# Two row blocks as one group in a fused graph kernel: grouping, late loads, written orders and a two-matmul turn with sums

## The chip, the cores and the metric

The kernel runs on all 8 cores of one Trainium2 chip, one batch element to a core, with no exchange between cores. The metric is the device time in microseconds of the slowest core. TensorE is called PE below, VectorE DVE, ScalarE ACT, GpSimd POOL and SyncE SP.

## The reference, cut to what matters

Per batch element x is 2048 x 64 and W (`adj`) is 2048 x 2048, all in float32:

```python
# layer 1
Ws  = 0.5 * (W + W.T)
K   = Ws * sigmoid(U @ U.T)                      # U: 2048 x 16
d   = rsqrt(max(K.sum(-1), 1e-12))
x   = layernorm(x + w_scale * (K * d[:, None] * d[None, :]) @ x)
# layer 2
A   = W + eye(2048)
out = (A @ x) / A.sum(-1, keepdims=True)
x   = layernorm(x + where(isnan(out), 0, out))
```

K is symmetric, so that only its upper triangle is computed and the rest is turned (transposed) from it.

## The kernel before, in words

The 2048 rows are 16 blocks of 128. W comes from memory already transposed, as v_sb, in 16.8 MB of loads; the matrix is cut into chunks of 4 blocks (512 columns) and the rows into groups (GROUPS, L20): rows 0 and 1 are a group each, and all the others go in pairs, 9 groups in all. A tile (group, chunk) is loaded whole: its row part and the mirror image below the diagonal (row_part, col_part, L71 to L79; the list LOADS is built at L108 to L123). SP issues the loads one after the other in this order (L967 to L980), with x in three parts between them.

A strip is one row block times one chunk on or right of the diagonal, 40 in all. For each one PE turns up to four 128 x 128 blocks of v_sb into a PSUM bank (strip, L554), DVE adds the straight blocks (L792), PE forms the logits of U @ U.T (gate, L569, or L566 as two matmuls of 64 columns each where the step follows a product), ACT takes the sigmoid (L667), and DVE multiplies both into K and sums the row (k, L804). For the strips of LOADED_GROUPS (L151) in the last chunk W itself is loaded a second time in its own orientation (load_w, L962 to L965), so that PE turns nothing; those of the last two rows of chunks (LATE_TILES) are loaded only after all products of rows 4 to 7 with column pair 0 are done (L983), since their place is in use until then.

The part of K below the diagonal is turned by PE (turn for two groups, L594; own for the one block inside a group, L587) and copied by ACT with a row sum, one copy for each target row (L678, L688). Six PSUM banks go round among strips, gates and turns: each must be emptied by its reader before it is used again. A row's degree (L817) gives d on POOL (L922, L924), the scaled row z (L927), and 32 products (L576): row m times one of two column pairs, each product two halves of 64 output partitions. Strips, gates, turns and products are mixed in one order for each engine that is written out by hand (L196 to L239).

Then the sums are turned back (y, L604), layer 1 is normed in parts on DVE, and layer 2 multiplies by A (layer, L617), with a column of ones for the denominator. Layer 2's output goes in four pieces (PIECES, L317): one of four, one of two and two of one block. A piece is copied by ACT (L700), turned by PE (out, L627), and normed by DVE (dve_ln2, L856 to L885): reciprocal of the denominator, the last channel as minus the sum of the 63 others, quotient, the sum with x, mean and variance, then the root on ACT, the scale on DVE (L893) and the store.

Of the kernel before, what the change touches and what calls it, by code (L numbers as in the profile page):

```python
# [5 lines left out]
ALU = mybir.AluOpType  # L6
# [13 lines left out]
GROUPS = [(0, 1), (1, 2)] + [(m, m + 2) for m in range(2, NB, 2)]  # L20
# [18 lines left out]
def chunk_of(m):  # L39
    return m // G  # L40
# [84 lines left out]
X_PARTS, X_GROUPS = [(0, 4), (4, 8), (8, NB)], (0, 2, 4)  # L125
# [25 lines left out]
LOADED_GROUPS, LOADED_COLS = (6, 7), NC_ - 1  # L151
# [6 lines left out]
DIAGONAL_FIRST = [min(n for n in TURNED_STRIPS if chunk_of(STRIPS[n][0]) == c == STRIPS[n][1]) for c in range(NC_)]  # L158
# [12 lines left out]
def straight_slot(m, c):  # L171
# [25 lines left out]
    move0 stat0 move3 move1 strip0 move2 gate0 gate1 strip1 gate2 gate3 gate4 stat1 strip2 gate5 turn0.2 gate6  # L197
    gate7 strip3 gate8 gate9 turn0.1 strip4 gate10 gate11 stat2 strip5 gate12 gate13 gate14 turn1.2 strip6
    prod0.1 turn0.8 turn0.5 stat3 gate15 strip7 gate16 turn0.6 gate17 gate18 strip8 prod0.0 turn0.7 gate19
    gate20 turn0.3 strip9 strip10 prod1.0 strip11 gate21 own2 turn1.4 gate22 strip12 prod1.1 turn1.6 gate23  # L200
    strip13 gate24 turn1.5 gate25 turn1.7 strip14 turn1.3 gate26 turn0.4 gate27 strip15 turn1.8 gate28 strip16
    strip17 gate29 prod2.1 prod2.0 prod3.0 turn2.3 strip18 gate30 strip19 turn3.4 prod3.1 strip20 own3 turn2.8
    turn2.4 turn2.7 strip21 gate31 turn2.6 strip22 turn2.5 strip23 prod4.0 strip24 own4 strip25 prod4.1 prod5.1
    strip26 gate32 turn3.6 turn3.5 strip27 prod5.0 turn3.8 turn3.7 strip28 strip29 prod6.1 gate33 prod7.1
    turn4.7 own5 strip30 turn4.5 turn4.6 strip31 turn5.6 gate34 strip32 strip33 prod6.0 gate35 prod8.0 prod8.1
    prod7.0 prod9.0 own6 turn4.8 turn5.8 gate36 turn5.7 turn6.7 gate37 strip38 prod10.0 gate38 prod9.1 prod10.1
    gate39 own7 turn6.8 turn7.8 strip39 own8 prod11.1 prod12.0 prod11.0 prod13.0 prod14.0 prod15.0 prod12.1 y0.0
    y0.1 prod15.1 prod13.1 prod14.1 layer0.0 layer1.0 y1.0 y1.1 layer2.0 layer3.0 layer0.1 layer1.1 layer4.0
    layer5.0 layer2.1 layer6.0 layer7.0 layer8.0 layer9.0 layer10.0 layer11.0 layer12.0 layer13.0 layer14.0
    layer15.0 layer3.1 layer4.1 layer5.1 out0 layer6.1 layer7.1 layer8.1 layer9.1 layer10.1 layer11.1 layer12.1  # L210
    layer13.1 layer14.1 layer15.1 layer0.2 layer1.2 layer2.2 layer3.2 out1 layer4.2 layer5.2 layer6.2 layer7.2
    layer8.2 layer9.2 layer10.2 layer11.2 layer12.2 layer13.2 layer14.2 layer15.2 layer0.3 layer1.3 layer2.3
    layer3.3 layer4.3 layer5.3 out2 layer6.3 layer7.3 layer8.3 layer9.3 layer10.3 layer11.3 layer12.3 layer13.3
    layer14.3 layer15.3 out3
"""
ACT_ORDER = """
    stack1 gate0 gate1 gate2 gate3 gate4 gate5 turn0.2 gate6 gate7 gate8 turn0.1 gate9 gate10 gate11 gate12
    gate13 turn1.2 gate14 turn0.8 turn0.5 gate15 gate16 turn0.6 gate17 gate18 gate19 turn0.7 gate20 turn0.3
    gate21 gate22 own2 turn1.4 gate23 turn1.6 gate24 gate25 turn1.5 turn1.7 turn1.3 gate26 turn0.4 gate27
    turn1.8 gate28 turn2.3 gate29 gate30 turn3.4 own3 turn2.8 turn2.4 turn2.7 turn2.6 gate31 turn2.5 own4  # L220
    turn3.6 turn3.5 gate32 turn3.8 turn3.7 gate33 turn4.7 own5 turn4.5 turn4.6 gate34 turn5.6 gate35 own6
    turn4.8 turn5.8 gate36 gate37 turn5.7 gate38 turn6.7 own7 turn6.8 gate39 turn7.8 own8 y0.0 y0.1 y1.0 y1.1
# [6 lines left out]
    strip21 k21 strip22 k22 strip23 degree5 k23 strip24 strip25 k24 k25 strip26 k26 degree6 strip27 k27 degree7
    strip28 k28 strip29 k29 strip30 k30 degree8 strip31 k31 strip32 degree9 strip33 k32 strip34 k33 k34 strip35  # L230
    degree10 k35 degree11 strip36 strip37 k36 k37 degree12 strip38 k38 degree13 strip39 k39 degree14 degree15
    center0 scale0 center1 scale1 center2 center3 scale2 scale3 center4 scale4 center5 center6 scale5 center7
    scale6 scale7 norm0 last0 norm1 last1 norm2 last2 norm3 last3
# [98 lines left out]
def build(nc, x, v_in, w_in, u, w_scale, out):  # L332
    with ExitStack() as ctx:
        def sb(name, shape, dt=F32):
            return ctx.enter_context(nc.sbuf_tensor(name, shape, dt))
# [4 lines left out]
        def sem(name):  # L340
            return ctx.enter_context(nc.semaphore(name))
# [6 lines left out]
        ones = sb("ones", [P, 32])  # L348
        row_parts = sb("row_parts", [P, NB, SLOTS])
# [87 lines left out]
        std2_ready = sem("std2_ready")  # L437
        rstd2_ready = sem("rstd2_ready")
# [417 lines left out]
        def dve_ln2(v, n):  # L856
            piece = PIECES[n]
            pair, q0, q1 = piece
            t, sq = of_piece(t2, piece), of_piece(sq2, piece)
            yn = yn2_bank[n][:, 0:(q1 - q0) * P].rearrange("p (n c) -> p n c", c=C)  # L860
            first, end = 2 * (pair * G + q0), 2 * (pair * G + q1)
            done = sum(ln2_steps(p) for p in PIECES[:n])
            v.wait_ge(yn2_ready, n + 1)
# [8 lines left out]

            v.wait_ge(ln2_step, done + 4)
# [22 lines left out]
        def dve_program(v):  # L896
            dve_setup(v)
            for kind, what in DVE_STEPS:
                if kind == "strip":
                    dve_s(v, *what)  # L900
                elif kind == "k":
                    dve_k(v, *what)
                elif kind == "degree":
                    dve_degree(v, *what)
                elif kind in ("move", "stat"):
                    dve_split(v, kind, *what)
                elif kind == "center":
# [137 lines left out]
```

## Time and profile before

| | |
|---|---|
| time, median of 3 runs | 118.11 us (117.93 to 118.4) |
| the profiled execution's own time | 117.82 us |
| its span (first to last instruction of the slowest core) | 116.1 us |
| cores, shortest and longest span | 114.9 and 116.1 us |
| busy: PE, DVE, ACT, POOL | 90%, 73%, 46%, 27% of the span |
| DMA | 19.68 MB, mean 170 GB/s |

The slices of the page (40 of 2.9 us each; a digit is the busy share in tenths, GB/s what the DMA engines moved) show the shape of the run:

```profile
PE   5945879999979999999999999999999999999910
DVE  1599999869998498976899095127787801999982
ACT  5363798887790869265591878022400002010110
DMA  1999899999999999999981500500000000002100
GB/s 61 186 241 293 222 343 313 342 359 308 289 347 285 304 341 340 301 303 347 332 292 69 181 0 0 181 6 0 0 0 3 0 6 0 0 0 92 49 23 23
```

The load fills the first 21 slices, PE has gaps in the first 12 and none from there to the last but two.

### The profile page before, as it was taken

To read this page: it belongs to the slowest core of one execution; us is meant where nothing else is said; L and a number is where in the kernel's file an instruction comes from. 1 tells how busy PE (TensorE), PEld (TensorE's weight loads), DVE (VectorE), ACT (ScalarE), POOL (GpSimd) and SP (SyncE) were. 2 spreads that over 40 slices of the span, in tenths; PEclk is the share of its full clock that TensorE was granted. 3 is DMA by queue.
4 is the path that set the end of the run, shared out by engine and by line. 5 is a ranking of instruction groups with operands and counts; after the bars stand their busy time and mean duration, and the time that the engine had idled before them with its cause. 6 is when DMAs were issued, how large, how long until landed. Compare 5 with 4: busy or idle time off the path is not lost.

```text
span 116.1 us, 2437 instructions; the slowest of 8 cores (114.9 to 116.1 us)
## 1 busy us (share of the span) xinstructions
PE 104.4 (90%) x795; PEld 64.4 (56%) x795; DVE 84.5 (73%) x306; ACT 53.8 (46%) x218; POOL 31.0 (27%) x79
## 2 busy tenths in 40 slices
PE   5945879999979999999999999999999999999910
PEld 4732544745653776467752835333566666679800
DVE  1599999869998498976899095127787801999982
ACT  5363798887790869265591878022400002010110
POOL 2000004030045006617248637814424400000000
PEclk9999999999999999999999999999999999999995
DMA  1999899999999999999981500500000000002100
GB/s 61 186 241 293 222 343 313 342 359 308 289 347 285 304 341 340 301 303 347 332 292 69 181 0 0 181 6 0 0 0 3 0 6 0 0 0 92 49 23 23
DMA packets 8220, 19.68 MB, mean 170 GB/s; under 512 B 1040, under 2 KB 2320, under 8 KB 8208
## 3 DMA queue, kind: packets, MB, share of 16 engines
q1 hardware_dynamic: 8064, 19.47, 53.7%
q8 instruction: 6, 0.10, 0.3%
q10 hardware_dynamic: 144, 0.07, 0.2%
q14 instruction: 6, 0.05, 0.1%
HBM read 19.01 MB, written 0.52 MB: 168 GB/s over the span
## 4 chain that ended last, share of the span: by engine, by line
PE 66%; DMA 15%; SPq 13%; DVE 2%; issue 1%; ACT 0%; DVEq 0%
PE acc L576 22%; PE acc L617 18%; DMA v_sb<-in_v 15%; SPq L972 12%; PE banks L594 8%; PE banks L554 7%; PE banks L617 6%; PE banks L627 1%; PE banks L569 1%; SPq L979 1%; PE banks L604 1%; PE banks L587 1%; PE banks L566 0%; SPq L968 0%; DVE k_sb L880 0%
## 5 line engine op out<-in xcount | busy, mean ns | idle before, releaser
L576 PE MATMUL acc<-k_sb,z_sb 128*64 128x512 f32 x128 | 30.9, 603 | 0.0
L688 ACT ACTIVATE k_sb<-banks 128x256 f32<-128x256 f32 (+1 forms) x71 | 23.9, 362 | 5.8 <-PE banks L594 5.5
L792 DVE TENSOR_TENSOR banks<-v_sb,banks 128x512 f32<-128x512 f32 (+3 forms) x36 | 21.7, 607 | 6.4 <-PE banks L554 6.1
L667 ACT ACTIVATE k_sb<-banks 128x512 f32<-128x512 f32 (+3 forms) x36 | 18.2, 549 | 9.6 <-PE banks L569 5.6
L804 DVE SCALAR_TENSOR_TENSOR k_sb<-banks,k_sb 128x512 f32<-128x512 f32 (+3 forms) x36 | 21.6, 604 | 1.1 <-ACT k_sb L667 0.2
L617 PE MATMUL acc<-v_sb,u_both 128*64 128x256 f32 (+1 forms) x184 | 21.4, 390 | 0.0
L554 PE MATMUL banks<-ident,v_sb 128*128 128x128 f32 x121 | 18.9, 277 | 0.7 <-DMA v_sb<-in_v 0.6
L594 PE MATMUL banks<-ident,k_sb 128*128 128x128 f32 x113 | 17.2, 276 | 0.3 <-DVE k_sb L804 0.3
L617 PEld LDWEIGHTS acc<-v_sb,u_both 128*64 128x64 f32 x184 | 12.9, 137 | 7.7 <-issue 0.9
L554 PEld LDWEIGHTS banks<-ident,v_sb 128*128 128x128 f32 x121 | 13.8, 140 | 5.8 <-DMA v_sb<-in_v 2.4
L594 PEld LDWEIGHTS banks<-ident,k_sb 128*128 128x128 f32 x113 | 13.0, 141 | 6.6 <-DVE k_sb L804 5.4
L688 ACT ACTIVATION_READ_ACCUMULATOR k_sb<-banks 128x1 f32 x71 | 16.1, 230 | 0.0
L922 POOL TENSOR_SCALAR d_sb<-deg 128x1 f32<-128x1 f32 x16 | 3.5, 219 | 44.1 <-DVE deg L817 44.0
L576 PEld LDWEIGHTS acc<-k_sb,z_sb 128*64 128x64 f32 x128 | 7.8, 136 | 12.0 <-issue 9.3
L569 PE MATMUL banks<-u_both 128*128 128x512 bf16 (+3 forms) x36 | 11.5, 357 | 2.2 <-DVE u_both L811 1.7
L924 POOL TENSOR_TENSOR d_sb<-d_sb,minus_half 128x1 f32<-128x1 f32 x16 | 9.1, 569 | 1.3
L933 POOL TENSOR_TENSOR v_sb<-v_sb,ident 128x128 f32<-128x128 f32 x16 | 7.9, 504 | 2.4 <-DVE k_sb L792 1.2
L941 POOL TENSOR_TENSOR rstd<-var,minus_half 128x2 f32<-128x2 f32 x8 | 5.5, 693 | 10.7 <-DVE var L844 10.7
L711 ACT ACTIVATE std<-k_sb,eps_ln 128x2 f32<-128x2 f32 (+2 forms) x4 | 1.2, 297 | 14.6 <-DVE k_sb L883 14.6
L617 PE MATMUL banks<-v_sb,u_both 128*64 128x128 f32 x128 | 7.6, 274 | 0.0
L700 ACT ACTIVATE k_sb<-acc 128x512 f32<-128x512 f32 (+1 forms) x2 | 1.0, 480 | 13.7 <-PE acc L617 13.7
L617 PEld LDWEIGHTS banks<-v_sb,u_both 128*64 128x64 f32 x128 | 7.0, 137 | 0.4 <-issue 0.2
(66 smaller groups left out, 96.0 us busy)
## 6 DMA issues: line engine op xcount, KB each, us to landing
v_sb<-in_v SPq DMA_DIRECT2D x21, 512.0 KB, 16.2
v_sb<-in_v SPq DMA_DIRECT2D x20, 256.0 KB, 8.5
k_sb<-in_w SPq DMA_DIRECT2D x2, 512.0 KB, 10.7
k_sb<-in_x SPq DMA_DIRECT2D x1, 512.0 KB, 3.5
v_sb<-in_v SPq DMA_DIRECT2D x2, 128.0 KB, 6.4
z_sb<-in_x SPq DMA_DIRECT2D x2, 128.0 KB, 11.3
z_sb<-in_x SPq DMA_DIRECT2D x1, 256.0 KB, 19.0
out_x<-k_sb SPq DMA_DIRECT2D x1, 256.0 KB, 4.0
```

The lines of the kernel that those rows point to most:

```text
L554: t = pe.transpose(bank[:, q * P:(q + 1) * P], v_block(strip_first(m, c) + q, m), ident[:, :])
L569: mm = pe.matmul(bank, u_stat[:, m * P:(m + 1) * P], moving, start=True, stop=True)
L576: mm = pe.matmul(acc[C * h:C * (h + 1), pair, :], z_sb[:, place(m), :], k_row(m, 2 * pair + h), start=(m == 0), stop=True, skip_group_chec ...
L594: t = pe.transpose(bank[:, at:at + P], block_of_k(r, q), ident[:, :])
L617: mm = pe.matmul(y2_bank[n][C * h:C * (h + 1), at:at + (end - q) * P], z1[:, place(m), 0:C], v_two(m, q + h * G, end + h * G), start=(m == ...
L667: act.activation(strip(m, c), bank, ACT.Sigmoid).then_inc(gate_ready, 1)
L688: act.activation(dst, src, ACT.Copy, accum_out=row_parts[:, place(q), turned_slot(g):turned_slot(g) + 1]).then_inc(kt_kept, 1)
L792: v.tensor_tensor(out, rows, other, ALU.add).then_inc(s_ready, 1)
L804: v.scalar_tensor_tensor(out=dst, in0=both, scalar=0.5, in1=factor, op0=ALU.mult, op1=ALU.mult, accum_out=row_parts[:, place(m), slot:slot ...
L924: g.tensor_tensor(d, d, minus_half[:, at:at + 1], ALU.pow).then_inc(z_step, 1)
L933: g.tensor_tensor(block, block, ident[:, :], ALU.add).then_inc(diag_added, 1)
L972: sp.dma_start(dst, src).then_inc(tile_in[t], 16)
```

## The change

GROUPS is now eight pairs, so rows 0 and 1 are one group with one set of tiles. Columns 0 and 1 lose their own layout below the diagonal. LOADED_GROUPS, by new numbers, are 5, 6 and 7: the last diagonal tile (rows 14 and 15) joins those loaded a second time, late, with only its two columns of blocks (load_w). For the two pieces of one block, out is no transpose any more but two matmuls against a 128 x 130 matrix (turner: twice 64 columns of the identity and a column with minus the sum of 63), so that the last channel comes from PE; turner is made on DVE after the last scale of layer 1. The last piece is normed by steps that are issued for one half of the 128 channels after the other. All four orders are new.

```diff
-GROUPS = [(0, 1), (1, 2)] + [(m, m + 2) for m in range(2, NB, 2)]
+GROUPS = [(m, m + 2) for m in range(0, NB, 2)]
-        if j == 0 and b < 2:
-            at = first * G + b * rows + a - first
-        else:
-            at = first * G + b // 2 * 2 * rows + (a - first) * 2 + b % 2
+        at = first * G + b // 2 * 2 * rows + (a - first) * 2 + b % 2
-X_PARTS, X_GROUPS = [(0, 4), (4, 8), (8, NB)], (0, 2, 4)
+X_PARTS, X_GROUPS = [(0, 4), (4, 8), (8, NB)], (0, 1, 3)
-LOADED_GROUPS, LOADED_COLS = (6, 7), NC_ - 1
+LOADED_GROUPS, LOADED_COLS = (5, 6, 7), NC_ - 1
 PE_ORDER, before:
-    move0 stat0 move3 move1 strip0 move2 gate0 gate1 strip1 gate2 gate3 gate4 stat1 strip2 gate5 turn0.2 gate6
-    gate7 strip3 gate8 gate9 turn0.1 strip4 gate10 gate11 stat2 strip5 gate12 gate13 gate14 turn1.2 strip6
...
-    prod7.0 prod9.0 own6 turn4.8 turn5.8 gate36 turn5.7 turn6.7 gate37 strip38 prod10.0 gate38 prod9.1 prod10.1
-    gate39 own7 turn6.8 turn7.8 strip39 own8 prod11.1 prod12.0 prod11.0 prod13.0 prod14.0 prod15.0 prod12.1 y0.0
 PE_ORDER, after:
+    move0 stat0 move3 strip0 move1 gate0 move2 gate1 strip1 gate2 gate3 strip2 gate4 gate5 gate6 own0 strip3
+    gate7 gate8 strip4 gate9 gate10 gate11 strip5 stat1 gate12 turn0.1 gate13 strip6 gate14 gate15 gate16 stat2
+    gate17 strip7 gate18 gate19 strip8 stat3 strip9 prod0.0 prod0.1 strip10 gate20 own1 gate21 strip11 prod1.1
...
+    prod6.0 prod7.0 gate34 gate35 prod8.1 prod8.0 turn3.5 own5 turn4.6 gate36 turn5.6 turn5.7 turn4.7 prod9.1
+    prod10.0 gate37 gate38 prod9.0 prod10.1 own6 gate39 turn6.7 own7 prod11.1 prod12.0 prod11.0 prod13.0
 pe_y2_turned:
+            if n in SUMMED:
+                pe_wait(pe, turner_made, 5)
+                for h in range(2):
+                    t = pe.matmul(yn2_bank[n][C * h:C * (h + 1), 0:2 * Z1],
+                                  y2_sb[:, pair, q0 * P + C * h:q0 * P + C * (h + 1)], turner[:, :],
+                                  start=True, stop=True, tile_position=(0, C * h))
 new on DVE:
+        def dve_turner(v):
+            v.memset(turner[:, :], 0.0).then_inc(turner_made, 1)
+            v.wait_ge(turner_made, 1)
+            for h in range(2):
+                own = ident[:, C * h:C * (h + 1)]
+                v.tensor_copy(turner[:, Z1 * h:Z1 * h + C], own).then_inc(turner_made, 1)
+                v.tensor_reduce(turner[:, Z1 * h + C:Z1 * (h + 1)], own[:, 1:C], AX.X, ALU.add, negate=True).then_inc(turner_made, 1)
+        def dve_ln2_by_block(v, n):
...
+            v.reciprocal(rden_p, yn[:, :, 0]).then_inc(ln2_step, 1)
+            for b in range(blocks):
+                v.wait_ge(ln2_step, done + 1)
+                v.tensor_tensor(t[:, b, :], yn[:, b, 1:Z1], rden_p[:, b:b + 1].to_broadcast([P, C]),
+                                ALU.mult).then_inc(ln2_step, 1)
+            for b in range(blocks):
+                v.wait_ge(ln2_step, done + 2 + b)
+                v.scalar_tensor_tensor(out=sq[:, b, :], in0=t[:, b, :], scalar=0.0, in1=x1_p[:, b, :], op0=ALU.max,
+                                       op1=ALU.add).then_inc(ln2_step, 1)
...
 load_w:
-            rows = quad_rows(quad_group(t[0]), t[1])[:, first % G:(end - 1) % G + 1, :]
-            sp.dma_start(rows, w_in[LOADED_TILES.index(t)]).then_inc(rows_in[t], 16)
+            c0 = first % G * P if t in LATE_TILES else 0
+            rows = quad_rows(quad_group(t[0]), t[1])[:, first % G:(end - 1) % G + 1, c0:]
+            sp.dma_start(rows, w_in[LOADED_TILES.index(t)][:, :, c0:]).then_inc(rows_in[t], 16)
```

## Rows read from the trace of the kernel before

**Rows 1.** Three stretches: busy time and instructions by engine, clock, DMA share, GB/s.

```profile
34.32:77.06 42.74, 42.74 (x269) 24.15 (x270) 29.27 (x88) 24.39 (x115) 20.93 (x54) 1.00 0.70 226
77.06:110.55 33.49, 33.47 (x340) 22.20 (x339) 23.91 (x126) 4.07 (x10) 6.01 (x10) 1.00 0.04 13
110.55:116.00 5.45, 0.33 (x1) 0.14 (x1) 2.98 (x15) 0.57 (x2) 0.00 (x0) 0.78 0.08 24
```

**Rows 2.** Chain in order of time, 34 to 78 us: start, duration, what.

```profile
17.34 16.93 DMA v_sb<-in_v
...
34.32 0.98 PE banks L554 x7
...
45.24 1.01 PE acc L576 x4
46.25 0.59 PE banks L554 x4
...
46.95 0.43 PE banks L554 x4
47.38 1.87 PE acc L576 x8
...
77.06 0.59 PE banks L604 x4
```

**Rows 3.** Timeline of the first 34 us, rows in which PE waits for a tile.

```profile
18.75 0.42 PEld L554 LDWEIGHTS banks<-ident,v_sb 128*128 128x128 f32 x4 [0.33 <-DMA v_sb<-in_v]
34.32 0.98 PE L554 MATMUL banks<-ident,v_sb 128*128 128x128 f32 x7 [0.60 <-DMA v_sb<-in_v]
```

**Rows 4.** Windows of 4 us, from 4 to 24 us.

```profile
4.00:8.00 4.00, 2.19 (x22) 1.73 (x21) 3.65 (x17) 2.86 (x6) 0.00 (x0) 1.00 1.11 264
8.00:12.00 4.00, 2.33 (x22) 1.55 (x20) 4.00 (x9) 1.20 (x2) 0.00 (x0) 1.00 0.92 254
12.00:16.00 4.00, 3.45 (x25) 2.27 (x26) 3.90 (x9) 3.53 (x11) 0.00 (x0) 1.00 0.92 277
16.00:20.00 4.00, 3.83 (x26) 2.10 (x25) 3.96 (x11) 3.67 (x13) 1.50 (x4) 1.00 1.04 328
20.00:24.00 4.00, 4.00 (x27) 2.18 (x26) 3.60 (x10) 3.31 (x17) 0.10 (x1) 1.00 0.99 345
```

**Rows 5.** DMA issues: count, KB each, median us to landing.

```profile
v_sb<-in_v SPq DMA_DIRECT2D x21, 512.0 KB, 16.2
v_sb<-in_v SPq DMA_DIRECT2D x20, 256.0 KB, 8.5
```

**Rows 6.** Timeline around the late load: SP and DVE.

```profile
63.24 0.33 SPq L965 DMA_DIRECT2D k_sb<-in_w  x1
66.82 1.16 DVE L792 TENSOR_TENSOR k_sb<-v_sb,k_sb 128x512 f32<-128x512 f32 x2 [1.83 <-DMA k_sb<-in_w]
```

**Rows 7.** Chain in order of time, last 8 us.

```profile
107.93 0.26 PE banks L627
...
110.90 0.34 PE banks L627
...
111.27 0.17 DVE rden L865
111.44 0.18 DVE last L866
111.62 0.20 DVE k_sb L868
111.82 0.08 DVE k_sb L871
...
111.92 0.30 DVE k_sb L874
...
112.58 0.35 DVE k_sb L880 x2
112.93 0.23 DVE k_sb L883 x2
```

**Rows 8.** Groups by line and shape: count, busy us, mean ns.

```profile
L874 DVE SCALAR_TENSOR_TENSOR k_sb<-k_sb,u_both 128x512 f32<-128x512 f32 x1 | 0.7, 692 | 0.0
L874 DVE SCALAR_TENSOR_TENSOR k_sb<-k_sb,u_both 128x128 f32<-128x128 f32 x2 | 0.6, 294 | 0.1
```

More of the change, by code:

```diff
@@ L155 @@
 TURNED_STRIPS = [n for n in range(NS) if n not in LOADED_STRIPS]
-DIAGONAL_FIRST = [min(n for n in TURNED_STRIPS if chunk_of(STRIPS[n][0]) == c == STRIPS[n][1]) for c in range(NC_)]
+DIAGONAL_FIRST = [min((n for n in TURNED_STRIPS if chunk_of(STRIPS[n][0]) == c == STRIPS[n][1]), default=None)
+                  for c in range(NC_)]
 def turned_no(s):
@@ L202 @@
[L202 to L205, printed above, removed]
-    prod7.0 prod9.0 own6 turn4.8 turn5.8 gate36 turn5.7 turn6.7 gate37 strip38 prod10.0 gate38 prod9.1 prod10.1
@@ new lines @@
+    turn0.4 gate22 gate23 strip12 gate24 strip13 turn0.5 turn0.7 prod1.0 strip14 gate25 gate26 turn0.3 turn0.2
+    strip15 gate27 turn0.6 gate28 strip16 strip17 prod2.0 prod2.1 prod3.0 turn1.2 strip18 prod3.1 strip19 own2
+    turn1.7 turn1.6 strip20 turn1.4 turn1.5 strip21 turn2.3 strip22 strip23 turn1.3 strip24 strip25 gate29
+    prod4.0 gate30 prod4.1 prod5.1 own3 strip26 turn2.6 turn2.4 gate31 strip27 turn2.5 gate32 turn2.7 strip28
+    strip29 prod5.0 gate33 prod6.1 prod7.1 strip30 turn3.4 own4 strip31 turn3.7 turn4.5 strip32 turn3.6 strip33
@@ L218 @@
[L218 to L222, printed above, removed]
@@ L223 @@
-    set0 out0 root0 out1 root1 out2 root2 out3 root3 store0
+    stack1 gate0 gate1 gate2 gate3 gate4 gate5 own0 gate6 gate7 gate8 gate9 gate10 gate11 gate12 turn0.1 gate13
+    gate14 gate15 gate16 gate17 gate18 gate19 own1 gate20 gate21 turn0.4 gate22 gate23 gate24 turn0.5 turn0.7
+    gate25 gate26 turn0.3 turn0.2 turn0.6 gate27 turn1.2 gate28 own2 turn1.7 turn1.6 turn1.4 turn1.5 turn2.3
+    turn1.3 gate29 own3 gate30 turn2.6 turn2.4 gate31 turn2.5 gate32 turn2.7 gate33 turn3.4 own4 turn3.7 turn4.5
@@ L224 @@
+    turn3.6 gate34 gate35 turn3.5 own5 turn4.6 turn5.6 gate36 turn5.7 turn4.7 gate37 gate38 own6 turn6.7 gate39
+    own7 y0.0 y0.1 y1.0 y1.1 set0 out0 root0 out1 root1 out2 root2 out3 root3 store0
 """
 DVE_ORDER = """
-    move0 stat0 move3 strip0 move1 k0 move2 strip1 k1 stat1 strip2 k2 strip3 k3 strip4 degree0 k4 stat2 strip5
-    k5 strip6 k6 stat3 strip7 k7 strip8 degree1 k8 strip9 k9 strip10 k10 strip11 k11 strip12 k12 strip13 k13
-    strip14 k14 degree2 strip15 k15 degree3 strip16 k16 strip17 k17 strip18 strip19 k18 k19 strip20 k20 degree4
@@ L229 @@
[L229 to L233, printed above, removed]
+    move0 stat0 move3 strip0 move1 k0 strip1 move2 k1 strip2 k2 strip3 k3 strip4 k4 strip5 stat1 k5 strip6 k6
@@ new lines @@
+    degree0 stat2 strip7 k7 strip8 degree1 strip9 k8 stat3 k9 strip10 k10 strip11 k11 strip12 k12 strip13 k13
+    strip14 k14 degree2 strip15 k15 degree3 strip16 strip17 k16 k17 strip18 k18 strip19 k19 strip20 k20 strip21
+    degree4 k21 strip22 k22 degree5 strip23 k23 strip24 k24 strip25 k25 strip26 k26 degree6 strip27 k27 degree7
+    strip28 strip29 k28 k29 strip30 k30 strip31 k31 degree8 strip32 k32 strip33 k33 strip34 strip35 degree9 k34
+    k35 degree10 degree11 strip36 strip37 k36 strip38 degree12 k37 k38 strip39 degree13 k39 degree14 degree15
@@ L239 @@
+    diagonal8 z9 z10 diagonal9 z11 diagonal10 z12 z13 z14 z15 diagonal11 diagonal12 diagonal13 ones0 diagonal14
+    first0 diagonal15 first1 first2 first3 first4 first5 first6 first7
 """
@@ L317 @@
 PIECES = [(0, 0, G), (1, 0, 2), (1, 2, 3), (1, 3, G)]
+SUMMED = [n for n, (_, q0, q1) in enumerate(PIECES) if q1 - q0 == 1]
+BY_BLOCK, BLOCK_STEPS = SUMMED[-1:], 5
 def ln2_steps(piece):
     _, q0, q1 = piece
-    return 7 + 2 * 2 * (q1 - q0)
+    if PIECES.index(piece) in BY_BLOCK:
+        return 2 + BLOCK_STEPS * 2 * (q1 - q0)
+    return (5 if PIECES.index(piece) in SUMMED else 7) + 2 * 2 * (q1 - q0)
 U_PARTS = [(0, G), (G, NB)]
@@ L348, in build @@
         ones = sb("ones", [P, 32])
+        turner = sb("turner", [P, 2 * Z1])
         row_parts = sb("row_parts", [P, NB, SLOTS])
@@ L708, in act_root @@
             piece = PIECES[n]
-            _, q0, q1 = piece
-            act.wait_ge(ln2_step, sum(ln2_steps(p) for p in PIECES[:n]) + 6 + 4 * (q1 - q0))
+            act.wait_ge(ln2_step, sum(ln2_steps(p) for p in PIECES[:n + 1]) - 1)
             act.activation(of_piece(std, piece), of_piece(mean_var, piece)[:, :, 1], ACT.Sqrt,
@@ L871, in dve_ln2 @@
             v.tensor_tensor(t[:, :, C - 1], of_piece(last, piece), of_piece(rden, piece), ALU.mult).then_inc(ln2_step, 1)
+        def dve_ln2_by_block(v, n):
+            piece = PIECES[n]
+            pair, q0, q1 = piece
+            first, blocks = 2 * (pair * G + q0), 2 * (q1 - q0)
+            done = sum(ln2_steps(p) for p in PIECES[:n])
+            yn = yn2_bank[n][:, 0:2 * Z1].rearrange("p (n c) -> p n c", c=Z1)
+            rden_p, t, sq = of_piece(rden, piece), of_piece(t2, piece), of_piece(sq2, piece)
+            x1_p = of_piece(x1, piece)
+            v.wait_ge(yn2_ready, n + 1)
+            v.reciprocal(rden_p, yn[:, :, 0]).then_inc(ln2_step, 1)
[7 more added lines that the diff above has]
+                                       op1=ALU.add).then_inc(ln2_step, 1)
+            for b in range(blocks):
+                v.wait_ge(ln2_step, done + 2 + blocks + b)
+                v.scalar_tensor_tensor(out=t[:, b, :], in0=t[:, b, :], scalar=0.0, in1=sq[:, b, :], op0=ALU.min,
+                                       op1=ALU.add).then_inc(ln2_step, 1)
+            for b in range(blocks):
+                v.wait_ge(ln2_step, done + 2 + 2 * blocks + b)
+                v.bn_stats(stats[:, first + b, :], t[:, b, :]).then_inc(ln2_step, 1)
+            for b in range(blocks):
+                v.wait_ge(ln2_step, done + 2 + 3 * blocks + b)
+                v.bn_aggr(mean_var[:, first + b, :], stats[:, first + b, :]).then_inc(ln2_step, 1)
+            v.wait_ge(ln2_step, done + 1 + BLOCK_STEPS * blocks)
+            v.tensor_tensor(t, t, spread(of_piece(mean_var, piece)[:, :, 0]), ALU.subtract).then_inc(ln2_step, 1)
@@ new lines, in dve_ln2 @@
+        def dve_ln2(v, n):
+            if n in BY_BLOCK:
+                return dve_ln2_by_block(v, n)
+            piece = PIECES[n]
+            pair, q0, q1 = piece
+            t, sq = of_piece(t2, piece), of_piece(sq2, piece)
+            first, end = 2 * (pair * G + q0), 2 * (pair * G + q1)
+            done = sum(ln2_steps(p) for p in PIECES[:n])
+            v.wait_ge(yn2_ready, n + 1)
+            if n in SUMMED:
+                yn = yn2_bank[n][:, 0:2 * Z1].rearrange("p (n c) -> p n c", c=Z1)
+                v.reciprocal(of_piece(rden, piece), yn[:, :, 0]).then_inc(ln2_step, 1)
+                v.wait_ge(ln2_step, done + 1)
+                v.tensor_tensor(t, yn[:, :, 1:Z1], spread(of_piece(rden, piece)), ALU.mult).then_inc(ln2_step, 1)
+                done -= 2
+            else:
+                dve_ln2_quotients(v, n, done)
@@ L910, in dve_program @@
                     dve_ln1_scale(v, *what)
+                elif kind == "turner":
+                    dve_turner(v)
                 elif kind == "norm":
```

33 lines of the change are left out of this document (15 added, 18 removed).

## The prediction

> **What bounds the kernel now.** I read the stretches first [rows 1], then the chain in order of time [rows 2], then the waits before the chain starts on PE [rows 3], and the last few microseconds last [rows 7]. The reader is to see three stages. From 34.32 to 77.06 us PE is busy 42.74 of 42.74 us and from there to 110.55 us 33.47 of 33.49 [rows 1]: no other engine comes near (DVE 29.27, ACT 24.39), so in both stages only PE's own work counts. Before 34.32 the chain is one long transfer, and PE stood 0.60 us for it [rows 2, 3]: strips 16 and 17 (seven transposes) need tile (3, 1), which lands then. In the last 5.45 us PE does one transpose; the rest is DVE, ACT and the store. The clock is 1.00 in both PE stages [rows 1], the upper level of 2.4 GHz, and nothing here makes PE idle longer, so I leave it alone.
>
> PE's prices come from the chain. Four transposes that follow transposes take 0.43 us, so 0.109 each; four right after a product take 0.59, so a change from 64-wide products to 128-wide work costs 0.15. Two products take 1.87 and one takes 1.01 right after transposes, so one costs 0.86 and the change back again 0.15 [rows 2]. A full gate I take as 0.217 (2 of a transpose). With these prices the old order from strip16 to y0.0 holds 153 transposes, 8 full gates' worth, 25 products and 17 changes of width: 16.68 + 1.74 + 21.50 + 2.55 = 42.5 us, against 42.74 measured. The prices hold, with 0.2 us over.
>
> **PE's work in the middle stage.** The same count for the new order from strip16: 150 transposes, 8 gates, 25 products, 13 changes. The turned blocks are 120 in both (113 + 7 before, 112 + 8 after), since a larger group only moves blocks between turns; the three that go are strips 38 and 39 (2 + 1 blocks), now loaded. The four changes fewer come from products that stand together. That removes 3 x 0.109 = 0.33 and 4 x 0.15 = 0.60, together 0.93 us. It counts in full, if PE never waits.
>
> What could make it wait: ACT's turn copies are no danger, since 28 narrow copies and their reads become 14 wide ones. The late loads grow by 256 KB, but the product that frees them (prod7.0) moves up: from strip33 on the old order has it after three other products and the new one after prod6.0 alone. Counting on from strip33, it ends near 60 us instead of 63.24, where the old late load starts, and DVE used that one 3.6 us later, at 66.82 [rows 6]. New data at 64 to 65 us, then about 4 us of DVE work for strips 36 to 39, which gives own6 and turn6.7 (PE comes to them near 69 us) what they need. Cost nothing; if the two late loads together came 4 us later, it would be that minus the slack of about 1 us. x is stored in z_sb after the same bytes as before (0, 1, 3 are the old 0, 2, 4). The diagonals that POOL does later (11 to 15) end near 79 us, ahead of layer 2 at about 79.5; each is some 0.5 us, so this has little room but is no term.
>
> **The first stage.** Tile order decides it. Old row 0 needed 2.0 MB for its four strips and each strip 0.25 to 0.45 MB more; now strips come in twos: tile (0, 0) is 0.77 MB, each next 1.0 MB. Strips 16 and 17 need the same 8.5 MB (with U and x) as before. The critical one is new tile (0, 3), 4.06 MB in with U, which brings strips 6 and 7. By the page's slices 3.90 MB were moved at 17.4 us, and old tile (1, 2), 3.67 MB in, landed at 18.75 us [rows 3] when 4.33 were moved: landings trail by 0.66 MB. So at the old rates new tile (0, 3) lands when 4.72 MB are moved, at 20.0 us. From strip6 to strip16 the new order has 14.24 us of PE work (60 transposes, 15.5 gates, 4 products, 6 changes, by the prices above); the old one has 14.11 there (60, 13.5, 4 and 8) and took 18.75 to 33.72, so 0.86 of stalls. New: 20.0 + 14.24 + 0.86 = 35.1 us at strip16, 0.8 later than 34.32.
>
> Against this stand the loads' sizes. In the first 3.84 MB all loads are 256 KB or less, rows of at most 2 KB; then they are mostly 512 KB, rows of 4 KB [rows 5]. From 4 to 16 us the engines moved 264, 254 and 277 GB/s at a mean share of 0.98; from 16 to 24 us 328 and 345 at 1.02 [rows 4]. Busy engines and a lower rate point to the small loads. In the new kernel these are nearly all 512 KB. At 336 GB/s the same 12 us would move 0.85 MB more, which is 2.5 us; the least is nothing, when the rate was low for another reason (eight cores starting together). I take half, 1.2 us, since no row tells these apart. Then tile (0, 3) lands at 18.8, PE is at strip16 at 33.9, and its tile is there at 33.1: 0.4 us gained. With the whole gain the limit is DVE, busy 3.96 of 4 us from 16 to 20 [rows 4], and PE came to strip6 at 18.4 before (18.75 less the wait of 0.33); then 33.0, 1.3 us gained. So this term is -0.4, with ends +0.8 and -1.3.
>
> One check further on: the new order does strip24 10.0 us after strip16, at 43.9, and with the old rates its tile (11.9 MB in, trailing by the 0.9 MB of tile (3, 1)) lands at 45.0; with 1.2 us off, 43.8. So no wait here, and some 0.4 us in case the loads are as slow as before, but then PE is late too.
>
> **Layer 2 and the tail.** out2: two halves of two passes each replace one transpose. A row is 0.26 for the transpose with its change of width [rows 7]; layer 2's 128-wide pairs run 40 records in 2.36 us of the chain, 0.236 for four. So -0.03. out3 is alone: the transpose took 0.34 [rows 7]; two passes of 130 columns end one pass (0.11) later: +0.1, with ends 0 and +0.3. The turner is 5 DVE steps before norm0, in a stretch where DVE waits 5.4 us for PE: nothing, and 1 us if that wait were gone.
>
> In the last norm the reduce and the small multiply go; but the reduce ran beside the reciprocal, so from the reciprocal's start the chain shrinks at first from 0.65 (111.27 to 111.92) to 0.52. By block: a 512-element step takes 692 ns, a 128-element one 294 [rows 8], so 1.04 ns an element and 64 elements take 0.227; with the gap of 0.02 a dependent step takes 0.25, and two independent 64-element steps start 0.14 apart (0.35 for two of 0.215 [rows 7]). Period for two blocks: 0.28, against 0.32. So: 0.20 to the first multiply, 3 x 0.28 to the first bn_stats at 1.04, the second block's bn_stats ends at 1.40, its bn_aggr at 1.59: 1.61 against 1.91 (111.27 to 113.18). That is -0.30. Least: the two blocks run one after the other, 0.45 a step for three steps instead of 0.32, and it is +0.1. Most: -0.45.
>
> By the Trainium skill, "VectorE: DVE Perf Modes", section on the TRN2 errata, a fixed latency is paid once per instruction, and many small tiles pay it each time; it advises tiles of 512 elements or more. By that rule the split of a 128-element step is a loss of one fixed part a step: the tail would be +0.1 instead of -0.2. The trace has the fixed part (0.16 us of 0.294) but hides it between steps that don't wait for each other: two bn_stats take 0.35 and not 0.43 [rows 7].
>
> **Sum.** -0.93 - 0.4 - 0.03 + 0.1 - 0.3 = -1.56 us, on the profiled execution's 117.82 us (span 116.1 and 1.7 around it): 116.3. The median of the runs is 0.3 higher, so the forecast is 118.11 - 1.5 = 116.6 us.
>
> **Rivals.**
> (a) The larger first loads bring the whole rate. For: the engines were busy all the time [rows 4]. Against: DVE is full there, too. First term -1.3: 118.11 - 0.93 - 1.3 - 0.23 = 115.6 us.
> (b) The rate doesn't change, and pairs of rows starve PE early. For: PE already stood for tiles at 18.75 and 34.32 [rows 3]. Against: the low rate of the first 16 us goes with small loads, which are gone [rows 4, 5]. +0.8 - 0.93 - 0.23: 117.7 us, no change.
> (c) The other side: tile (0, 3) lands late, because a 512 KB load takes 16.2 us to land and a 256 KB one 8.5 [rows 5]. Place: strips 6 and 7 in PE's first stage. Every microsecond of it goes on to the end, since PE is full from there. With 20.0 us giving (b)'s -0.36, it loses from a landing at 20.4 us on; at 21.6 us it is +1.2: 119.3 us. Against: the 16.2 us is mostly time in the queue behind others.
> (d) The split norm and the two-pass turn cost as the per-instruction rule says, +0.1 and +0.3 instead of -0.3 and +0.1: 118.11 - 0.93 - 0.4 + 0.4 = 117.2 us. The Trainium skill's errata section, cited above, is the rule for it.
>
> **How the numbers follow.** Forecast 0.50, (a) 0.18, (b) 0.15, (c) 0.08, (d) 0.09. About 0.5% (0.6 us) is what can be told from no change. The forecast, (a) and (d) are faster: 0.77; (b) is the same: 0.15; (c) slower: 0.08. The range, 115.3 to 118.0, holds the forecast, (a), (d) and (b), and leaves out (c) and a bit on the fast side.
>
> **What would show it.** Right: the windows from 4 to 16 us at over 300 GB/s; PE's strip16 (seven L554) at 33 to 34.3 us and y0.0 some 41.8 us behind it; no PE wait for DMA or in_w after it; from the last out's DVE reciprocal to the subtraction 1.6 us. Wrong: PE idle for v_sb between 18 and 30 us (b, c); a wait for in_w or for an ACT copy between 60 and 72 us; bn_stats of the last piece later than 1.2 us behind the reciprocal (d).

## The result and the profile after

| | before | after |
|---|---|---|
| median of 8 runs | 118.2 us (117.68 to 118.56) | 117.65 us (116.79 to 119.22) |
| ratio, 95% interval | 1 | 0.9926 (0.9897 to 0.9955) |
| the same, measured again with 12 runs on a second and a third chip | 118.88 and 119.26 us | 0.9923 (0.9896 to 0.9949) and 0.9929 (0.9898 to 0.9960) |
| mean over the cores' spans, second chip | 116.39 us | 115.13 us |
| longest core's span, second chip, mean over runs | 117.12 us | 116.14 us |

By the ratios the change is worth 0.87, 0.92 and 0.85 us. The forecast was 1.5. The last two rows already tell much: the average core gains 1.26 us, the slowest of the eight, which is the metric, 0.98 (1.23 and 0.84 on the third chip).

The profiled execution of after (its own time is 119.22 us) is one of two in which cores of one die lag, and the ratio leaves such executions out while the median of 117.65 us does not. Its undisturbed cores are used below, and its two late ones for what made them late. Its cores, with span and mean granted clock:

```profile
core 1: 114.0 us, clock 0.999
core 2: 115.7 us, clock 0.990
core 3: 113.9 us, clock 0.995
...
core 5: 117.5 us, clock 0.985
core 6: 113.9 us, clock 1.000
core 7: 117.3 us, clock 0.982
```

Before the change the eight spans lay within 1.2 us; here within 3.6. In another execution of the same kernel (after_again below) they lie within 2.2:

```profile
core 0: 114.6 us, clock 1.000
core 1: 114.0 us, clock 0.995
...
core 4: 116.2 us, clock 0.980
```

In the mean over the runs the eight spans lie 1.5 and 1.8 us apart before (second and third chip) and 2.0 and 2.5 us apart after.

**The middle stage.** Core 3 of after, timeline of PE (start, duration, line): strip16, and y0.0, which begins 1.9 us before that of [rows 2].

```profile
33.21 0.93 PE L558 MATMUL banks<-ident,v_sb 128*128 128x128 f32 x7
...
75.18 0.66 PE L608 MATMUL banks<-ident,k_sb 128*128 128x128 f32 x4
```

Counting the transposes of v_sb to find strip16 on each core, and taking only cores without a wait for a tile between, strip16 to y0.0 took 42.6 to 42.7 us before and 41.9 to 42.0 after: about 0.7 us less.

One of the things that stand against the 0.93 forecast is in the rows of PE's weight loads (PEld), on core 3 between strip24 and strip25:

```profile
43.83 0.42 PEld L558 LDWEIGHTS banks<-ident,v_sb 128*128 128x128 f32 x4 [0.21 <-DVE k_sb L815]
```

PE waits here for a PSUM bank: strip25 takes the one of strip21, which DVE's step k21 (L815) has to empty first. The row of the matmuls hides it, since their ends are modelled and overlap. On the six cores that have this stop, strips 24 and 25 take 1.08 us up to the next gate; on core 1, which waited for the tile just before them, 0.93. So the wait costs 0.15 us, and before has no such stop in this stage.

**The tail.** Core 3 of after, chain in order of time from out2 on; it answers [rows 7]:

```profile
106.08 0.22 PE banks L633 x4
106.30 2.21 PE banks L621 x40
...
108.86 0.47 PE banks L633 x4
...
109.35 0.18 DVE rden L900
...
109.55 0.35 DVE k_sb L903 x2
109.91 0.27 DVE k_sb L907 x2
110.17 0.27 DVE k_sb L911 x2
110.45 0.26 DVE k_sb L915 x2
110.71 0.23 DVE k_sb L918 x2
...
110.96 0.30 DVE k_sb L920
```

From the reciprocal to the subtraction it is 1.61 us (109.35 to 110.96) instead of 1.91. Each of the pairs of 64-element steps that follow the first (L907, L911, L915) takes 0.26 to 0.27 us, where one step of 128 took 0.33 with its gap. The lone turn takes 0.49 from its start to the reciprocal instead of 0.37.

**The first stage**, on three cores of after. PE's timeline, the step strip4, which needs tile (0, 2): on core 3

```profile
14.46 0.66 PE L558 MATMUL banks<-ident,v_sb 128*128 128x128 f32 x4 [0.30 <-DMA v_sb<-in_v]
```

and on core 5, 3.04 us later:

```profile
17.50 0.66 PE L558 MATMUL banks<-ident,v_sb 128*128 128x128 f32 x4 [2.85 <-DMA v_sb<-in_v]
18.00 0.67 PE L573 MATMUL banks<-u_both 128*128 128x128 bf16 x3
18.49 1.04 PE L558 MATMUL banks<-ident,v_sb 128*128 128x128 f32 x4
```

After this wait the same four transposes take 1.04 us instead of 0.60. The windows of core 5 (PE, PEld, DVE, ACT, POOL busy; granted clock, DMA share, GB/s) say why:

```profile
14.00:18.00 4.00, 0.99 (x7) 0.60 (x7) 1.40 (x5) 1.45 (x5) 0.00 (x0) 1.00 0.89 242
18.00:22.00 4.00, 4.00 (x22) 3.22 (x20) 3.22 (x7) 2.63 (x9) 0.00 (x0) 0.57 1.04 359
```

PE was nearly idle for 2.85 us, and then its granted clock was 0.57 over 4 us, most of it at the lower level, 1.2 GHz. Core 5's y0.0 is at 78.73 us, 3.55 behind core 3's: 3.04 for the tile and 0.5 more, which goes with the clock.

The same happens in after_again. Core 4, the longest there, waits at strip4, too; its timeline and its window of 16 to 20 us:

```profile
16.04 1.12 PE L558 MATMUL banks<-ident,v_sb 128*128 128x128 f32 x4 [1.82 <-DMA v_sb<-in_v]
16.00:20.00 4.00, 3.96 (x21) 3.22 (x22) 2.32 (x5) 1.61 (x4) 0.00 (x0) 0.57 1.00 228
```

Its y0.0 is at 77.36 us, 2.05 behind core 1's, where strip4 began 1.68 us earlier. The clock need not fall: in after_third core 3 stood 1.89 us for a tile before 20.23 us, and its window of 20 to 24 us has a granted clock of 1.00.

### The profile page after: what moved, and what is told of

The parts are those of the page before. It is cut to its first block, busy times and chain, and to the rows that moved or that the text cites. A ratio compares the mean times of both kernels' runs of the same rounds, so it can differ in the third digit from the quotient of the medians.

```text
span 117.5 us, 2416 instructions; the slowest of 8 cores (113.9 to 117.5 us)
## 1 busy us (share of the span) xinstructions
PE 104.2 (89%) x800; PEld 66.1 (56%) x800; DVE 84.4 (72%) x310; ACT 51.7 (44%) x190; POOL 31.4 (27%) x79
## 4 chain that ended last, share of the span: by engine, by line
PE 79%; DMA 11%; DVE 3%; SPq 3%; ACT 2%; issue 1%; DVEq 0%
PE acc L580 25%; PE acc L621 18%; DMA v_sb<-in_v 11%; PE banks L598 11%; PE banks L558 11%; PE banks L621 6%; PE banks L573 3%; SPq L1041 2%; PE banks L608 1%; PE banks L591 1%; ACT k_sb L679 1%; PE banks L570 1%; PE banks L639 1%; ACT k_sb L700 1%; DVE k_sb L815 1%; PE banks L633 1%
## 5 line engine op out<-in xcount | busy, mean ns | idle before, releaser
L803 DVE TENSOR_TENSOR banks<-v_sb,banks 128x512 f32<-128x512 f32 (+3 forms) x34 | 20.9, 622 | 8.4 <-PE banks L558 8.3
L700 ACT ACTIVATE k_sb<-banks 128x256 f32<-128x256 f32 x56 | 20.9, 402 | 8.0 <-PE banks L598 7.8
L815 DVE SCALAR_TENSOR_TENSOR k_sb<-banks,k_sb 128x512 f32<-128x512 f32 (+3 forms) x34 | 20.9, 618 | 0.8
L679 ACT ACTIVATE k_sb<-banks 128x512 f32<-128x512 f32 (+3 forms) x34 | 16.8, 544 | 8.2 <-PE banks L573 8.0
L598 PE MATMUL banks<-ident,k_sb 128*128 128x128 f32 x112 | 16.0, 279 | 0.0
L700 ACT ACTIVATION_READ_ACCUMULATOR k_sb<-banks 128x1 f32 x56 | 12.6, 226 | 0.0
L573 PE MATMUL banks<-u_both 128*128 128x512 bf16 (+3 forms) x34 | 10.7, 367 | 1.9 <-DVE k_sb L815 1.7
```

What stands on the lines that cost most here:

```text
L573: mm = pe.matmul(bank, u_stat[:, m * P:(m + 1) * P], moving, start=True, stop=True)
L598: t = pe.transpose(bank[:, at:at + P], block_of_k(r, q), ident[:, :])
L679: act.activation(strip(m, c), bank, ACT.Sigmoid).then_inc(gate_ready, 1)
L700: act.activation(dst, src, ACT.Copy, accum_out=row_parts[:, place(q), turned_slot(g):turned_slot(g) + 1]).then_inc(kt_kept, 1)
L803: v.tensor_tensor(out, rows, other, ALU.add).then_inc(s_ready, 1)
L815: v.scalar_tensor_tensor(out=dst, in0=both, scalar=0.5, in1=factor, op0=ALU.mult, op1=ALU.mult, accum_out=row_parts[:, place(m), slot:slot ...
```

## The experiments

Each variant ran 12 times beside the kernel before on the same chip, all eight cores. Because the slowest core is noisy, the mean over the cores' spans is given with the ratio; it needs no assumption about which core is last. The number in brackets behind it is that of before on the same chip.

**What each part is worth: old groups, tail alone, old tail.** The first has the edits below in the kernel before, and the turner and the norm by blocks; the second only the latter two; the third is the changed kernel without them.

```diff
 old_groups (GROUPS and orders as before)
-LOADED_GROUPS, LOADED_COLS = (6, 7), NC_ - 1
+LOADED_GROUPS, LOADED_COLS = (6, 7, 8), NC_ - 1
-    ... gate37 strip38 prod10.0 ... turn7.8 strip39 own8
+    ... gate37 prod10.0 ... turn7.8 own8
 old_tail (in the changed kernel)
-SUMMED = [n for n, (_, q0, q1) in enumerate(PIECES) if q1 - q0 == 1]
+SUMMED = []
```

> The kernel before with the turner and the by-block norm of the last piece alone. From its undisturbed core in the trace of after: reciprocal to subtraction 1.61 us instead of 1.91, the lone turn 0.12 dearer, out2 with the changes of width round it 0.19 cheaper: 0.3 to 0.4 us faster than before. Rival (each instruction pays its fixed part again): not faster, or up to 0.2 slower.

Measured: 0.9971 (0.9941 to 1.0001), mean core 116.09 us (116.44). -0.35 us by either, though the interval of the ratio just reaches 1: the tail is worth what the trace says.

> The changed kernel's late load of the last diagonal tile, turner and by-block norm, but the groups (rows 0 and 1 apart), the loads and the orders of before, with strips 38 and 39 taken out of PE's order. Theory (grouping gives the median core about 1 us and the slowest core much less, since two-row tiles land late on single cores): y0 0.33 us earlier than before on each core and the tail 0.35 shorter, so 0.5 to 0.8 us faster than before, with the cores' spans as close together as before (within 1.3 us) and no wait for v_sb over 1 us before 20 us. That would equal the whole gain of the change in the slowest core. Rival (the grouping and the orders carry the gain in the slowest core, too): at most 0.35 us faster than before.

Measured: 0.9976 (0.9953 to 0.9999), mean core 116.08 (116.44). -0.3 us, no more than tail_alone; the expectation of 0.5 to 0.8 fails and the rival holds. Its signs fail, too: in the profiled execution the spans lie 3.2 us apart, and core 1 stands 1.51 us for tile (1, 0) before 16.50 us. Late tiles on single cores come with the old loads, too. The grouping and the orders are needed for the gain. The missing transposes themselves do show. PE in the chain's last part before the products of rows 9 and 10, timeline of core 0, first tail_alone:

```profile
67.33 0.33 PE L577 MATMUL banks<-u_both 128*128 128x384 bf16 x1
67.50 0.38 PE L562 MATMUL banks<-ident,v_sb 128*128 128x128 f32 x2
67.81 1.08 PE L584 MATMUL acc<-k_sb,z_sb 128*64 128x512 f32 x4
```

then old_groups:

```profile
66.27 0.33 PE L578 MATMUL banks<-u_both 128*128 128x384 bf16 x1
66.52 1.08 PE L585 MATMUL acc<-k_sb,z_sb 128*64 128x512 f32 x4
```

0.48 and 0.25 us from gate to product: two transposes are gone. From the first own-block turn of this stretch to y0.0 it is 13.00 us in tail_alone and 12.69 in old_groups, so 0.31 us by the trace, of the 0.33 that the prediction has for three transposes. Why the mean core doesn't keep these 0.31 us I can't say; the first stage of different executions differs by more than that, and no run isolates it.

> The changed kernel with out and the norm of before (no turner, no by-block), all else new. If the tail's gain is as read, 0.3 to 0.4 us slower than the changed kernel, so 0.4 to 0.6 us faster than before; in the same run of eight cores the spread stays wide (2 us and more between cores in some executions), since the first loads are those of the change. Rival: equal to the changed kernel.

Measured: 0.9955 (0.9922 to 0.9989), mean core 115.44 (116.44). The ratio is 0.35 us short of the changed kernel's, as expected; in the spans the longest core is 1.4 us above the median one, against 0.8 before.

**The last tile in the new order: last_turned.**

```diff
-LOADED_GROUPS, LOADED_COLS = (5, 6, 7), NC_ - 1
+LOADED_GROUPS, LOADED_COLS = (5, 6), NC_ - 1
-    prod10.0 gate37 gate38 ... turn6.7 own7
+    prod10.0 gate37 strip38 gate38 ... turn6.7 strip39 own7
```

> The changed kernel with the last diagonal tile turned by PE again (LOADED_GROUPS 5 and 6, strip38 put back before gate38 and strip39 before own7), all else as changed. By the forecast's price 3 transposes and one change of width there: 0.33 us slower than the changed kernel, up to 0.6. By old_groups beside tail_alone (equal within 0.1 us in the mean over cores): 0 to 0.15 us slower.

Measured: 0.9965 (0.9932 to 0.9997), mean core 115.78 (116.39), beside after_again with 115.13. So 0.65 us slower in the mean, twice the value expected by the forecast's price (0.33) and just above its upper end (0.6); the other expectation (up to 0.15) fails. The chain of last_turned, core 0, tells what I had left out:

```profile
65.11 1.96 PE acc L580 x8
67.07 0.16 PE banks L570 x2
67.23 0.37 PE banks L558 x2
67.60 0.11 PE banks L573
67.71 1.87 PE acc L580 x8
```

The two transposes stand between gates that otherwise run as halves of 64 beside the products, so they bring two changes of width: 0.37 for two transposes and 1.87 for two products, each with 0.15 in it. 3 x 0.109 + 2 x 0.15 = 0.63 us. The prices of the prediction are right here, within 0.2 us: strip16 to y0.0 takes 42.6 to 42.8 us on the cores without a wait for a tile, 0.7 to 0.8 more than after. In the old order the strip stood on the 128-wide side anyway and costs only its transposes. The value of an omitted step depends on its neighbours. And 42.6 to 42.8 us is no less than the 42.6 to 42.7 of before: with strips 38 and 39 put back, the new order as such gains nothing in this stage, though it counts two changes of width fewer than the old one.

**The rate of the first loads: split_loads, x_first, x_later.**

```diff
 split_loads
-                sp.dma_start(dst, src).then_inc(tile_in[t], 16)
+                for m0 in range(0, size, size // PARTS_OF[n]):      # 2 parts in group 0, else 1
+                    m1 = m0 + size // PARTS_OF[n]
+                    sp.dma_start(dst[:, :, m0:m1], src[:, :, m0:m1]).then_inc(tile_in[t], 16)
 x_first
-                    if n == X_AFTER[k]:
+                    if n == (last_load((0, 0)) if k == 0 else X_AFTER[k]):
 x_later
+X_AFTER[0] += 1
```

> The changed kernel with each load of group 0 cut into two of half the columns (256 KB, rows of 2 KB, as before the change), in the same order. If the larger first loads were what raised the rate from 265 to 320 GB/s between 8 and 16 us, the rate falls back to 250 to 280, tile (0, 2) lands later on all cores, and the kernel is 0.5 to 1.5 us slower than the changed one. Rival (the rate doesn't depend on the size, and large loads only make single cores late): the rate stays, the late waits of 2 to 3 us before strip4 go, and it is up to 0.5 us faster.

Measured: 0.9975 (0.9946 to 1.0005), mean core 115.88 (116.44): 0.5 to 0.6 us slower than the changed kernel by ratio, 0.7 by the mean core. A part of what the rival expects shows all the same: no core has a wait over 1.3 us for a tile before 20 us, and the cores' spans lie 1.7 us apart in the mean over the runs, beside 1.6 for the kernel before and 2.4 for old_tail, which has the large loads, on the same chip. One trace doesn't show that large loads make single cores late; last_turned has them, too, and no such wait over 0.8 us. GB/s, mean over the eight cores of each profiled execution:

| us | before | after | after_again | after_third | split_loads | x_first |
|---|---|---|---|---|---|---|
| 8 to 10 | 296 | 341 | 303 | 319 | 340 | 324 |
| 10 to 12 | 232 | 312 | 321 | 302 | 260 | 312 |
| 12 to 14 | 292 | 305 | 311 | 329 | 270 | 286 |
| 14 to 16 | 329 | 258 | 302 | 293 | 333 | 311 |
| 16 to 18 | 341 | 240 | 228 | 177 | 264 | 317 |
| MB moved by 20 us | 4.92 | 4.93 | 4.81 | 4.78 | 4.79 | 4.96 |

The size does something (290 GB/s from 8 to 14 us in split_loads, 312 to 319 with the large loads, 273 before). But a dip of 2 us stands in every column except x_first, below the level of the windows around it (in split_loads a second, flatter one at 10 to 14 us). Core 3 of before, windows of 2 us:

```profile
8.00:10.00 2.00, 0.67 (x6) 0.22 (x4) 2.00 (x5) 0.60 (x1) 0.00 (x0) 1.00 0.98 318
10.00:12.00 2.00, 1.62 (x13) 1.01 (x13) 1.97 (x5) 1.08 (x2) 0.00 (x0) 1.00 0.91 191
12.00:14.00 2.00, 1.91 (x15) 1.22 (x13) 1.97 (x5) 2.00 (x9) 0.00 (x0) 1.00 0.99 312
```

and of after:

```profile
14.00:16.00 2.00, 1.70 (x16) 1.33 (x15) 1.66 (x5) 1.76 (x6) 0.00 (x0) 1.00 0.95 344
16.00:18.00 2.00, 1.46 (x12) 0.83 (x10) 2.00 (x5) 1.38 (x6) 0.00 (x0) 1.00 0.71 174
```

It stands where the first part of x is due, behind 2.0 MB before and 3.8 MB after.

> The changed kernel with the first part of x (128 KB, rows of 1 KB) issued right behind tile (0, 0) instead of behind tile (0, 3). In after the rate falls to about 200 GB/s in one window of 2 us at 14 to 18 us, in before at 10 to 12 us, each time about where this load is due. If the load makes the dip, the window moves to 5 to 8 us and 14 to 18 us shows 300 GB/s and more; tile (0, 2) is then 0.4 us later by bytes and 0 to 1 us less late on single cores, and the kernel is within 0.5 us of the changed one. Rival (the dip has another cause, such as the cores starting together): it stays where it is and the kernel is up to 0.4 us slower.

Measured: 0.9954 (0.9915 to 0.9993), mean core 115.48 (116.39). The dip went: 16 to 18 us has 317 GB/s instead of 228, and on cores 0, 2, 4 and 7 the window of 6 to 8 us has 98 to 189, where after has 167 on core 2 and 306 to 331 on the other three. The load of x makes it. The waits of single cores stayed (2.47 us on core 0 at strip4, for tile (0, 2); 2.79 on core 5 at strip2, for tile (0, 1)), so the dip at 16 us isn't what makes single cores late, and the kernel is 0.35 us in the mean slower than the changed one.

> The changed kernel with the first part of x issued one load later, behind tile (1, 0)'s single load instead of behind tile (0, 3). x_first has shown that this load makes the dip in the rate. If strips 8 and 9 (tile (1, 0)) are what PE and DVE wait for at 17 to 20 us, they come 0.4 us earlier and the kernel is 0 to 0.3 us faster than the changed one; if z0 then waits for x (products 0 at 21.7 us), up to 0.5 us slower.

Measured: 0.9956 (0.9918 to 0.9994), mean core 115.29 (116.43), beside after_third with 0.9929 and 115.20: no gain. The dip followed the load once more: 18 to 20 us has 235 GB/s in the mean over the cores, where the three executions of after have 274 to 313.

**Queue depth: held_back.**

```diff
+                if t == (0, 3) and LOADS[n - 1][0] != t:
+                    sp.wait_ge(tile_in[(0, 1)], TILE_NEEDS[(0, 1)])
```

> The changed kernel, with SP waiting until tile (0, 1) has landed before it issues tile (0, 3) and what follows, so that at most 1 MB stands behind that tile. If single cores are late with tile (0, 2) because later loads in the queues take their engines' time, the waits over 1 us before strip4 go and the longest core comes closer to the mean, at some cost for the later tiles. If the engines simply finish unevenly or memory is slow for a core, the waits stay, and the kernel is 0 to 1.5 us slower than the changed one since the queues run dry for a moment.

Measured: 1.0042 (1.0011 to 1.0072), mean core 115.75 (116.39), longest core 1.75 us above the median one. The longest core has come no closer. Timeline of PE at strip4 on core 4 of held_back:

```profile
16.01 0.66 PE L558 MATMUL banks<-ident,v_sb 128*128 128x128 f32 x4 [1.40 <-DMA v_sb<-in_v]
```

So a wait over 1 us stays there, though none of 2 to 3 us is in this one trace. Others come before strip6 (1.75 us on core 3), for the tile (0, 3) that was held back, and before strip24 (1.24 and 1.67 us on cores 1 and 5, two of the longest), where the changed kernel has 0.40 at most in its three traces. The test is weaker than its expectation: the edit keeps the queue behind tile (0, 1) short, but once that has landed, SP issues all later loads behind tile (0, 2), which is still on its way. Whether what stands behind a tile in the queues makes it late is therefore not shown. Why single cores get an early tile 1 to 3 us after the others stays open.

**The norm by blocks, and repeats: whole_steps, after_again, after_third.**

```diff
-BY_BLOCK, BLOCK_STEPS = SUMMED[-1:], 5
+BY_BLOCK, BLOCK_STEPS = [], 5
```

> The changed kernel with BY_BLOCK empty: the turner stays, the last norm runs in whole steps of 128 elements. By the trace of the changed kernel, where piece 2 is normed in whole steps: from reciprocal to subtraction 1.77 us instead of 1.61, so 0.16 us slower than the changed kernel. By the rule that each instruction pays its fixed part, 0.3 us faster than it.

Measured: 0.9930 (0.9895 to 0.9964), mean core 115.34, beside after_third's 115.20. The ratio can't tell 0.17 us; the chain of whole_steps on core 0 can:

```profile
109.59 0.18 DVE rden L933
...
109.79 0.30 DVE k_sb L935
...
111.37 0.30 DVE k_sb L951
```

1.78 us against 1.61. So of the 0.30 us that DVE saves at the end, 0.13 come from the channel that PE sums and 0.17 from the blocks.

> The changed kernel as it is, beside the kernel before on this chip and for comparison with the variants. Both theories: 0.5 to 1.0 us faster than before (0.87 us on the first chip); mean over cores 1.3 us shorter, longest core only 0.6 to 1.0 us shorter, since single cores wait 1 to 3 us for a two-row tile before 20 us. Rival (the wide spread was of the first chip's or of the profiled execution alone): mean and longest core gain the same.

Measured: 0.9923 (0.9896 to 0.9949), mean core 115.13 (116.39), longest 116.14 (117.12).

> The changed kernel as it is, for comparison on the same chip with the two variants beside it: 0.8 to 1.1 us faster than before, as in the two measurements so far; mean over cores 1.2 to 1.4 us shorter.

Measured: 0.9929 (0.9898 to 0.9960), mean core 115.20 (116.43), longest 116.56 (117.40).

## The prediction, step by step

The time, 117.65 us, lies in the range and on the forecast side, but the gain of 0.87 us is 0.6 of the 1.5 us forecast. By its terms:

| term | forecast | shown |
|---|---|---|
| middle stage | -0.93 | -0.7 (strip16 to y0.0) |
| first stage | -0.4 | about -0.2 in the mean core, by subtraction only: -1.26 + 0.7 + 0.36 |
| out2, out3 | +0.07 | -0.07 (-0.04 and -0.15 at out2 and the layer behind it, +0.12 at out3) |
| last norm | -0.30 | -0.30 |
| slowest core against mean | 0 | +0.3 |

**Prices of PE's work.** Near where they could be tested alone: 0.33 us counted for the three transposes and 0.31 measured (old_groups), 0.63 counted for last_turned and 0.65 in the mean core, 0.7 to 0.8 in its stage. The middle stage's sum was 0.93 and 0.7 came. The prediction had it count in full if PE never waits, and named the late loads and ACT's copies as what could make it wait. What came was another wait, for the bank that DVE empties before strip25: 0.15 us on most cores. The last 0.1 us is open.

**The first stage: the step that failed.** The prediction read the low rate of [rows 4] as the price of small loads, and so took 1.2 us of earlier tiles. The loads' size does raise the rate between 8 and 14 us, but half of the low value came from the dip of the first part of x, which stood in those windows before and has only moved behind them. By 20 us both kernels have moved the same, 4.9 MB (4.8 in the repeats of after, 4.7 and 4.75 in tail_alone and old_groups, which load as before). The windows over 300 GB/s from 4 to 16 us that I had named as the sign of being right came in part: 325 and 314 GB/s on core 1 from 8 to 16 us, but 215 from 4 to 8. And the conclusion was wrong all the same: a rate must be compared over a stretch that holds the same loads.

The other sign, strip16 at 33 to 34.3 us, could not tell the kernels apart, since on the cores of before it starts at 32.7 to 34.3 us. In the mean over the eight cores it starts at 33.6, 34.7 and 34.4 us with the old loads (before, tail_alone, old_groups) and at 34.3, 34.0 and 34.3 with the new ones (after, after_again, after_third). Executions differ by more than the 0.4 us forecast, and no gain in the first stage shows in these traces.

The critical tile was half right. I took tile (0, 3), strips 6 and 7, and in after_third the longest waits are for it (1.89, 1.73 and 1.10 us on cores 3, 7 and 6). In after and after_again they are for (0, 2) at strip4. And rival (c), a late two-row tile from which every microsecond goes on to the end, was right in its mechanism and wrong in its scope: waits of more than 1 us come on three or four of the eight cores in each of these executions, not on all, and those of 1.8 us and more on one or two. The old loads have such waits, too (up to 1.61 us in tail_alone), but the longest core lies further from the median one with the new: 1.0 and 1.5 us on the second and third chip, against 0.7 and 1.0. Since the time is the slowest core's, this takes back 0.3 us (longest core -0.98, mean core -1.26) of what the mean core gains. Its price has a part that I had excluded when I wrote that nothing makes PE idle longer: after a wait of 2.85 us the clock was 0.57 for 4 us, which cost another 0.5 us. That stretch lay outside what I had looked at.

**The tail.** Right: 1.61 us forecast and shown, and its parts within 0.04 us (a stage takes 0.27 instead of 0.28, the first bn_stats starts at 1.02 instead of 1.04). The Trainium skill ("VectorE: DVE Perf Modes", the section on the TRN2 errata) has each instruction pay its fixed latency, which made rival (d). The traces of after and whole_steps decide for this chain, against the rule: two independent 64-element steps take 0.27 us and one 128-element step 0.33. Each of the two takes 0.21 to 0.22 us, but the second starts 0.13 to 0.14 us after the first.

**The late loads and the diagonals** cost nothing: SP issues both late loads at 59.7 us on core 1 of after_again, as forecast near 60, DVE takes the first at 64.8 (forecast 64 to 65), and PE has no wait for them. POOL's last diagonal ends at 78.1 us on core 3 of after (near 79 forecast), and PE waits for none.

## What to carry to other kernels

Where eight cores share the memory and the slowest counts, look at the wait for early tiles on all cores and not on one: here the average core gained 1.2 to 1.3 us and the slowest 0.8 to 1.0. A sign that is to show a forecast right must be one that the kernel before doesn't have already. A stretch of low DMA rate is first to be set against what was in the queue then. In a chain of dependent DVE steps on small tiles, two halves issued in turn are shorter than one whole, and removing a step on PE is worth its own time plus the changes of tile width that it brings with its place in the order.

## What the runs showed of the hardware

- A load of 128 KB in rows of 1 KB between larger loads (256 KB in rows of 2 KB before, 512 KB in rows of 4 KB after) goes with about 2 us at 177 to 250 GB/s in the mean over the cores, where the windows around have 270 to 313. The dip moves with the load (x_first, x_later).
- With all cores streaming, the same tile is there up to 3 us later on one core than on another (strip4 at 14.46 and 17.50 us in after, at 14.36 and 16.04 in after_again), and which core is late changes from run to run.
- After 2.85 and 1.82 us without work PE's granted clock was 0.57 of full over 4 us (after and after_again), and four transposes took 1.04 us instead of 0.60. After a wait of 1.89 us in after_third it stayed at 1.00.
- A PE row can be busy throughout and still hold a wait: 0.15 us for a PSUM bank showed only in the idle time of the weight loads (0.21 us) and in the spacing of the transposes.
